# Two cross-attention layers on one core: layer 1's output projection placed inside the closing steps of its attention

**Profiler page.** The page is one execution under the profiler, slowest core; times in us unless marked ns, Lnnn a source line. Parts: engine busy times, 40 slices in busy tenths (PEclk is TensorE's granted clock), DMA queues, the critical chain, the costliest instruction groups (busy, mean ns, idle before and its releaser), DMA issues. The chain is left out here.

```text
span 1582.3 us, 31375 instructions
## 1 busy us (share of the span) xinstructions
PE 1396.8 (88%) x12780; PEld 877.3 (55%) x12780; DVE 866.5 (55%) x1535; ACT 698.0 (44%) x1335; POOL 511.6 (32%) x544
## 2 busy tenths in 40 slices
PE   3864998998989855899999999999999999999968
PEld 2432565565556542454455666666666666666653
DVE  5654677676776528542443554554454555454544
ACT  4442565665665543421122444444444444444441
POOL 5701566566565657001000111121111211212124
PEclk9996999999999868899999999999999999999979
DMA  6324443433423204302243232323232332322221
GB/s 208 88 72 99 97 115 99 117 98 97 126 70 84 56 21 142 120 2 107 94 156 79 65 103 65 95 65 103 65 93 47 75 80 51 103 66 65 58 89 63
DMA packets 123999, 138.33 MB, mean 87 GB/s; under 512 B 57296, under 2 KB 99792, under 8 KB 121808
## 3 DMA queue, kind: packets, MB, share of 16 engines
q1 hardware_dynamic: 123856, 136.33, 32.4%
HBM read 61.73 MB, written 20.87 MB: 52 GB/s over the span
## 5 line engine op out<-in xcount | busy, mean ns | idle before, releaser
L595 POOL TENSOR_TENSOR attn_probs<-attn_p,attn_probs 128x400 f16<-128x400 f32 (+1 forms) x288 | 284.2, 993 | 855.3 <-ACT attn_probs L1059 852.1
L1253 DVE TENSOR_REDUCE attn_nmax<-attn_p_max 100x1 f32<-100x722 f32 x256 | 231.8, 905 | 199.1 <-PE attn_p_max L839 196.9
L822 PE MATMUL attn_p_proj<-kv_w_v,attn_ctxT 128*128 128x512 f16 (+1 forms) x1152 | 264.3, 379 | 0.0
L817 PE MATMUL attn_p_proj<-attn_ctxT,kv_w_k 128*128 128x361 f16 x1536 | 249.1, 317 | 4.1 <-DVE attn_knat L1286 3.5
L1049 ACT ACTIVATE attn_p<-attn_p_sc,attn_score_bias 128x400 f32<-128x400 f32 x192 | 113.5, 591 | 291.5 <-PE attn_p_sc L868 291.4
L1059 ACT CAST attn_probs<-attn_p 128x400 f16<-128x400 f32 (+1 forms) x384 | 197.7, 517 | 0.0
L817 PEld LDWEIGHTS attn_p_proj<-attn_ctxT,kv_w_k 128*128 128x128 f16 x1536 | 144.5, 97 | 88.6 <-DVE attn_knat L1286 9.7
L1049 ACT ACTIVATE attn_p<-attn_p_sc 128x400 f32<-128x400 f32 x192 | 96.4, 502 | 189.4 <-PE attn_p_sc L864 178.9
L822 PEld LDWEIGHTS attn_p_proj<-kv_w_v,attn_ctxT 128*128 128x128 f16 (+1 forms) x1152 | 110.4, 101 | 111.0
L822 PE MATMUL attn_p_proj<-l_w_v,attn_ctxT 128*128 128x512 f16 (+1 forms) x576 | 142.2, 400 | 0.2 <-DVE attn_kscaled L1282 0.2
L817 PE MATMUL attn_p_proj<-attn_ctxT,l_w_k 128*128 128x361 f16 x768 | 132.8, 325 | 2.3 <-DVE attn_kscaled L1282 2.0
(11 more groups left out here) (195 smaller groups left out, 2468.0 us busy)
## 6 DMA issues: line engine op xcount, KB each, us to landing
kv_w<-attn_knat SPq DMA_DIRECT2D x128, 180.5 KB, 3.4
attn_kstack<-attn_knat SPq DMA_DIRECT2D x192, 90.2 KB, 2.2
ctx_turned<-attn_ctxT SPq DMA_DIRECT2D x8, 1444.0 KB, 8.8
attn_ctxT<-ctx_turned SPq DMA_DIRECT2D x8, 1444.0 KB, 7.9
attn_kstack_b<-attn_knat SPq DMA_DIRECT2D x64, 180.5 KB, 3.6
attn_c<-in_ctx_dram SPq DMA_DIRECT2D x40, 256.0 KB
rows_wo_w<-in_L_xattn_w_dram SPq DMA_DIRECT2D x8, 512.0 KB, 3.6
cols_w_w<-in_L_xattn_w_dram SPq DMA_DIRECT2D x4, 1024.0 KB, 5.6
```

Source lines behind the costliest of these rows:

```text
L595: eng.tensor_tensor(probs[:r, g % 2, 1, t, :HG * SQ], p32[:r, t % 3, :], probs[:r, g % 2, 0, t, :HG * SQ], ALU.subtract).then_inc(p_lo_mad ...
L817: last = pe.matmul(bank[:, :HALF], w_k[:, wa, k, c0 + m * P:c0 + (m + 1) * P], ctxT[:, cpar, ca, k, n * HALF:(n + 1) * HALF], **flags)
L822: last = pe.matmul(bank[:r, :], ctxT[:, cpar, ca, k, P * t:P * t + r], w_v[:, wa, k, c0:c0 + E], **flags)
L1253: dve.tensor_reduce(nmax[:SQ, hh:hh + 1], p_max[:SQ, :, :HALF], AX.XY, ALU.max, negate=True).then_inc(max_made, 1)
```

**Old kernel.**

| | us |
|---|---|
| median of 3 runs | 1586.68 (1583.17 to 1588.06) |
| profiled execution | 1584.04, of which the span is 1582.3 |
| TensorE busy in the span | 1396.8 (88%) |
| VectorE busy | 866.5 (55%) |
| ScalarE busy | 698.0 (44%) |
| GpSimd busy | 511.6 (32%) |
| mean granted TensorE clock | 0.952 of full |

**Computes.**

```python
def _L1_xattn_ref(q, k, v, Wq, Wk, Wv, Wfc, gamma, beta):
    residual = q                                  # layer 0's output, 8 x 100 x 512
    qh = (q @ Wq).reshape(b, sq, H, DK)           # H, DK = 16, 64
    kh = (k @ Wk).reshape(b, sk, H, DK)
    vh = (v @ Wv).reshape(b, sk, H, DV)
    attn = jnp.einsum('bqhd,bkhd->bhqk', qh / jnp.sqrt(jnp.float32(DK)), kh)
    attn = attn + gaussian_w
    weights = jax.nn.softmax(attn, axis=-1)
    out = jnp.einsum('bhqk,bkhd->bqhd', weights, vh).reshape(b, sq, H * DV)
    out = out @ Wfc + residual
    mu = jnp.mean(out, axis=-1, keepdims=True)
    var = jnp.mean((out - mu) ** 2, axis=-1, keepdims=True)
    out = (out - mu) * jax.lax.rsqrt(var + LN_EPS) * gamma + beta
    return out
```

**Modification.** The stage rows_fc is gone; the attention of layer 1 does its work. Six row tiles of the output have up to 128 rows (0 to 640 in five, then 640 to 700), and the last has the 100 rows of the last batch. Half a row tile is the 12 matmuls with one of the two halves of Wfc, which belong to the even and the odd units. In step 16 half a row tile stands behind each of slots 1 to 10. The row tile of 60 rows and the first half of the last one stand in step 17 behind the last product with the values, and the last half stands behind the last transposes. The accumulators are the banks of the projection and of the maxima. Residual, gamma and beta go where the context lay. The norm takes four full-width passes on VectorE for each row tile, and one power of a column on GpSimd; ScalarE has no part in it. The halves of Wfc are loaded and split in steps 14 and 15 (four slots each), the first into layer 0's output weights, the second into the columns of Wk that the even units use.

```diff
+CLOSING = [(P * T, P) for T in range(5)] + [(640, 60), (700, 100)]
...
+        self.close = {1 + i: divmod(i, 2) for i in range(10)} if layer == 1 else {}
...
+        def row_bank(T):
+            return (p_proj, p_max)[T // 2 % 2][:, T % 2, :]
+
         def next_tiles(s, j):
 
-            n = ET * len(next_weights)
-            first = (NSLOT - n) // 2 + 1
-            return [divmod(j - first, ET)] if isinstance(s, int) and s == U and first <= j < first + n else []
...
+            first = (NSLOT - ET) // 2 + 1
+            i = s - U if layer == 0 else s - (U - 2)
+            return [(i, j - first)] if 0 <= i < len(next_weights) and first <= j < first + ET else []
...
                 def unit(u, prep):
                     load_q(u, u % 2, u // 2)
+                    if u == U - 2:
+                        sp.wait_ge(proj_ready, NPROJ * u)
+                        load_next_weight(0)
+                    if u == U - 1:
+                        sp.wait_ge(next_lo_made, ET)
+                        load_next_weight(1)
...
-            load_next_weights(sp)
...
+                sp.wait_ge(next_lo_made, ET * len(next_weights))
+                for T in range(RT):
+                    if T == 5:
+                        sp.wait_ge(proj_ready, NPROJ * U)
+                        sp.dma_start(g_row, gain_d.partition_broadcast(P)).then_inc(g_loaded, 16)
+                        sp.dma_start(b_row, shift_d.partition_broadcast(P)).then_inc(b_loaded, 16)
+                    r0, r = CLOSING[T]
+                    sp.dma_start(res[T][:r], res_d[r0:r0 + r, :]).then_inc(res_loaded[T], 16)
+                for T, (r0, r) in enumerate(CLOSING):
+                    sp.wait_ge(rows_made, T + 1)
+                    sp.dma_start(out_d[r0:r0 + r, :], res[T][:r]).then_inc(rows_stored, 16)
...
+            def close_rows(T, half):
+
+                r0, r = CLOSING[T]
+                if T == 0 and half == 0:
+                    pe.wait_ge(next_lo_made, ET * len(next_weights))
+                    pe.wait_ge(proj_freed, NPROJ * U)
+                    pe.wait_ge(misc_freed, sl.misc_count(U - 1, ("out", 0)))
+                if T == 2 and half == 0:
+                    pe.wait_ge(max_made, U * NG * HG)
+                if T >= 4 and half == 0:
+                    pe.wait_ge(rows_summed, T - 3)
+                if T == RT - 1:
+                    pe.wait_ge(misc_freed, sl.misc_count(U + half, ("out", 0)))
+                _src, w_hi, w_lo = next_weights[half]
+                for k in range(ET):
+                    for i, (a, b) in enumerate(PARTS):
+                        last = pe.matmul(row_bank(T)[:r], outT[half][:, a, k, r0:r0 + r], (w_hi, w_lo)[b][:, k, :],
+                                         start=(half == 0 and k + i == 0), stop=(half == 1 and k == ET - 1 and i == 2))
+                if half == 1:
+                    last.then_inc(rows_ready, 1)
...
+                    if s == U and j in sl.close:
+                        close_rows(*sl.close[j])
+                    if layer == 1 and s == U + 1 and j == PV_T + HG - 1:
+                        close_rows(RT - 2, 0)
+                        close_rows(RT - 2, 1)
+                        close_rows(RT - 1, 0)
+                    if layer == 1 and s == U + 1 and j == sl.out_t:
+                        close_rows(RT - 1, 1)
...
+            def sum_rows(T):
+                r = CLOSING[T][1]
+                dve.wait_ge(rows_ready, T + 1)
+                dve.wait_ge(res_loaded[T], 16)
+                dve.scalar_tensor_tensor(res[T][:r], row_bank(T)[:r], 1.0 / WS, res[T][:r], ALU.mult, ALU.add).then_inc(rows_summed, 1)
+                dve.wait_ge(rows_summed, T + 1)
+                dve.bn_stats(row_stats[:r, T, :], res[T][:r]).then_inc(row_stats_made, 1)
+                dve.wait_ge(row_stats_made, T + 1)
+                dve.bn_aggr(row_mv[:r, T, :], row_stats[:r, T, :]).then_inc(row_mv_made, 1)
+                dve.wait_ge(row_mv_made, T + 1)
+                dve.tensor_scalar(row_rstd[:r, T:T + 1], row_mv[:r, T, 1:2], last_eps, None, ALU.add).then_inc(row_var_made, 1)
+                dve.wait_ge(g_loaded, 16)
+                dve.scalar_tensor_tensor(res[T][:r], res[T][:r], row_mv[:r, T, 0:1], g_row[:r], ALU.subtract, ALU.mult).then_inc(rows_centred, 1)
+
+            def finish_rows(T):
+                r = CLOSING[T][1]
+                dve.wait_ge(rows_centred, T + 1)
+                dve.wait_ge(row_rstd_made, T + 1)
+                dve.wait_ge(b_loaded, 16)
+                dve.scalar_tensor_tensor(res[T][:r], res[T][:r], row_rstd[:r, T:T + 1], b_row[:r], ALU.mult, ALU.add).then_inc(rows_made, 1)
...
+                    if s == U and sl.close.get(j - 1, (0, 0))[1] == 1:
+                        T = sl.close[j - 1][0]
+                        if T >= 1:
+                            finish_rows(T - 1)
+                        sum_rows(T)
+                    if layer == 1 and s == U + 1 and j == PV_T + HG:
+                        finish_rows(RT - 3)
+                        sum_rows(RT - 2)
+                    if layer == 1 and s == U + 1 and j == sl.out_t + 1:
+                        finish_rows(RT - 2)
+                        sum_rows(RT - 1)
+                        finish_rows(RT - 1)
...
+            def row_rstds(T):
+                r = CLOSING[T][1]
+                pool.wait_ge(row_var_made, T + 1)
+                pool.tensor_tensor(row_rstd[:r, T:T + 1], row_rstd[:r, T:T + 1], row_power[:r, :], ALU.pow).then_inc(row_rstd_made, 1)
+
             def out_lo(s):
...
                     if outs and j == sl.out_t - 1:
                         out_lo(s)
+                    if s == U and sl.close.get(j - 1, (0, 0))[1] == 1:
+                        row_rstds(sl.close[j - 1][0])
+                    if layer == 1 and s == U + 1 and j == PV_T + HG:
+                        row_rstds(RT - 2)
+                    if layer == 1 and s == U + 1 and j == sl.out_t + 1:
+                        row_rstds(RT - 1)
...
-                g_row, b_row = keep1.sb("g_row", [P, E]), keep1.sb("b_row", [P, E])
-                rows_stage(nc, "rows_fc", ident16, x2_d, w=w_fc, lhs=o1_parts, norm=(1e-6, g_row, b_row), store=out_rows,
-                           vectors=[(g_row, gamma), (b_row, beta)])
```

More of the change, by code:

```diff
@@ L429, in attention @@
 def attention(nc, layer, ctx_d, ctxT_d, q_d, w_k, w_v, kb_col, vb_row, ident, ident16, eps, score_bias, outT,
-              next_weights, queries, room=None, opening=None):
+              next_weights, queries, room=None, opening=None, closing=None):
     sl = Slots(layer)
@@ L487, in attention @@
         oparts = late("oparts", [P, 2, E], F16)
-        next_w32 = [ctxT[:, i].rearrange("p a k s -> p (a k s)")[:, :2 * ET * E].bitcast(F32).rearrange("p (k n) -> p k n", n=E)
-                    for i in range(len(next_weights))]
-        next_loaded, next_hi_made = sc.sem("next_loaded"), sc.sem("next_hi_made")
+        ctx_room = [ctxT[:, i].rearrange("p a k s -> p (a k s)") for i in range(2)]
+        next_w32 = ctx_room[0][:, :2 * ET * E].bitcast(F32).rearrange("p (k n) -> p k n", n=E)
+        next_loaded = [sc.sem(f"next_loaded{i}") for i in range(len(next_weights))]
+        next_hi_made, next_lo_made = sc.sem("next_hi_made"), sc.sem("next_lo_made")
         if layer == 0:
@@ L558, in attention @@
         ctxT_moved = [sc.sem(f"ctxT_moved{i}") for i in range(2)]
+        if layer == 1:
+            res_d, out_d, gain_d, shift_d, last_eps = closing
+            at_row = lambda i, n: ctx_room[i][:, 2 * E * n:2 * E * (n + 1)].bitcast(F32)
+            res = [at_row(0, T) for T in range(5)] + [at_row(1, T) for T in range(2)]
+            g_row, b_row = at_row(1, 2), at_row(1, 3)
+            row_stats, row_mv = sc.sb("row_stats", [P, RT, 6]), sc.sb("row_mv", [P, RT, 2])
+            row_rstd, row_power = sc.sb("row_rstd", [P, RT]), sc.sb("row_power", [P, 1])
+            res_loaded = [sc.sem(f"res_loaded{T}") for T in range(RT)]
+            (g_loaded, b_loaded, rows_ready, rows_summed, row_stats_made, row_mv_made, row_var_made, row_rstd_made, rows_centred,
+             rows_made, rows_stored) = (sc.sem(n) for n in (
+                 "g_loaded", "b_loaded", "rows_ready", "rows_summed", "row_stats_made", "row_mv_made", "row_var_made",
+                 "row_rstd_made", "rows_centred", "rows_made", "rows_stored"))
         if layer == 0:
@@ L646, in load_q, with load_next_weight @@
                     sp.dma_start(qstack[1][:DK, par], part(1)).then_inc(q_loaded[par], 16)
+            def load_next_weight(i):
+                sp.dma_start(next_w32, next_weights[i][0]).then_inc(next_loaded[i], 16)
             def queries_stored():
@@ L775, in _ @@
                     sp.wait_ge(ctxT_moved[i], 16 * (B // 2))
-            load_next_weights(sp)
+                sp.wait_ge(proj_ready, NPROJ * U)
+                load_next_weight(0)
+            else:
+                sp.wait_ge(next_lo_made, ET * len(next_weights))
```

(25 more changed lines are left out.)

**After the run.** The kernel needs nearly the same time, 0.46% less.

| | before | changed |
|---|---|---|
| median of 7 runs, us | 1585.31 (1580.54 to 1588.06) | 1574.93 (1574.13 to 1580.36) |
| ratio, 95% interval | | 0.9954 (0.9938 to 0.9970) |
| profiled execution, span, us | 1582.3 | 1577.9 |

The change is faster by 0.46%, some 7.3 us of 1585, where 14.2 us were forecast. The two medians are 10.4 us apart, but the runs of either kernel spread over 6 us and more, so I go by the ratio and its interval. The median itself lies in the forecast range; the ratio, taken on 1586.68, gives 1579.4 us, above the range.

The account below looks back on a forecast made before the run. TensorE was taken to bound the kernel up to 1506 us. Behind that, matmuls (11.5, 3, about 36), stalls (3, 2.5) and tail (5.5) made 61.5 us instead of 76.3; with 0.5 for the split, 1572.5 us, range 1568.5 to 1577.5.

Parts of the forecast that it names:

- forecast range: Whole kernel: 1568.5 to 1577.5 us around a predicted 1572.5 us.
- The direction and its cause: Steps 16 and 17: projection matmuls moved there fill TensorE's idle and low-clock time; chance of faster 0.94.
- The size: Behind 1506 us: 61.5 us instead of 76.3, 14.8 less, or 14.3 with the weight split's cost.
- matmul work of TensorE at full clock: Behind 1506 us: step 16's own matmuls 11.5 us, step 17's 3, the output projection about 36.
- lost by a half clock: Behind 1506 us: the sum took full clock for all matmuls and held 0 us for a lower one.
- TensorE's waits: Stalls of 3 us where step 16 starts and 2.5 before the last 12 matmuls.
- from the last matmul to the end: Behind the projection: four VectorE passes and one power, then 2.7 us of store and end; 5.5 us in all.
- split, in steps 14 and 15: Weight split moved beside VectorE, busy 11.83 us of 22, and ScalarE, busy 11.34; cost put at 0.5 us.
- Two of the waits: Start of step 16, 3 us; before the last 12 matmuls, 2.5, GpSimd taking a power ahead of its 1.15 us pass.
- The step that failed most: Between step 16's end and the last product with the values: the list of stalls named none there.
- The tail: End of kernel: 5.5 us, of which 2.7 store and end; ScalarE's and GpSimd's full row passes go.
- The strongest case against: Clock doesn't recover in step 16, projection at 1.2 GHz throughout: 36 us more, some 1608; chance of slower 0.02.

**Why the prediction was half right.**

**The direction and its cause held.** The prediction said that TensorE is idle or slow in the last two steps of layer 1's attention, and that the output projection, put there, is hidden in part. That is what made the kernel faster. TensorE was busy 15.02 of 22 us at a clock of 0.77 in step 16, and with the projection there 37.68 of 40 at 0.96. With all of the projection put back behind the attention's last transposes, and everything else of the change kept, the kernel took 0.9991 of the time before (0.9977 to 1.0006), against 0.9954 (0.9938 to 0.9970) and, measured again, 0.9940 (0.9920 to 0.9960) with it inside: the interleaving is the cause of the gain.

**The size did not.** 14.3 us were forecast; by the ratio 7.3 came. The forecast was a sum of what TensorE does and waits for behind 1506 us, where step 16 begins to leave it idle. From the point that answers to 1506 us of the kernel before (9.14 us behind the start of the output copy of step 15, so 1509.58 in the trace after) to the end of the span the forecast was 61.5 us, and the trace has 68.3. Ahead of it, steps 14 and 15 grew by 2.35 us where 0.5 was forecast. Term by term, in us:

| | forecast | trace |
|---|---|---|
| matmul work of TensorE at full clock | 50.5 | 49.6 |
| lost by a half clock | 0 | 2.9 |
| TensorE's waits | 5.5 | 8.3 |
| from the last matmul to the end | 5.5 | 7.5 |
| split, in steps 14 and 15 | 0.5 | 2.35 |

The trace's waits are 5.0, 1.4 and 0.7 us and the 1.2 us of the 2.0 at the start of step 16 that lie behind the chosen point; its first line is what remains of 68.3 when the next three are taken off. The 2.9 is 1.7 for the first 12 matmuls of the projection (4.28 us instead of 2.59) and 1.2 for the 72 small matmuls behind the 5.0 us wait (3.39 us from the first start to the last, 2.18 at full clock). With both of the causes below removed, the trace has no half clock before its last matmul, and the same remainder, 49.6.

Two of the waits were foreseen, and where they were said to be: 2.0 us at the start of step 16 (3 forecast), and 1.4 and 0.7 us ahead of the last 12 matmuls (2.5 forecast), where GpSimd's power of a column stood ahead of its pass, as the prediction said.

**The step that failed most: no wait was put between the end of step 16 and the last product with the values.** The longest wait stood there, between the two that were foreseen, and was not in the sum. The kernel before has a wait of 1.7 us for the same product in its trace:

```profile
PE attn_p_pv L895 <- DVE attn_probs L595: 1.7, 1, 1.7
```

So the sum could have had a wait there. The rest came with the change. In slot 11 of step 16 VectorE had the finishing of one row tile and the sums of the next ahead of the last low half of the probabilities, because the diff puts them inside the loop over slots and that low half comes behind the loop. TensorE waited 5.0 us for a pass of 0.56 us. With the low half put first, and nothing else changed, the wait was 2.0 us, and VectorE could start on the next row tile 9.7 us behind its copy of the product with the values in slot 11, where it had been 13.9 and 15.0 us (two traces of the changed kernel). It was 9.7 again with the split's passes left out as well. It could have been read from the diff: every line that VectorE gets in slot 11 was there, and whether TensorE needs what stands behind them is the question that the sum never asked.

**The clock was taken as full all through.** The sum had nothing for it, and gave no reason. In both traces of the changed kernel it went to half behind the 5.0 us wait, for 3.4 us in one and 6.8 in the other, and so it did when only the split's passes were left out; in the two kernels with the low half put first (with the split and without) it stayed at 1.00 there. With the whole projection behind the attention the wait was 2.0 us as well, TensorE had been busy only 18.48 of 24 us in step 16, and the clock did fall behind it: the length of the wait alone doesn't decide it. Behind the 2.0 us wait for the maxima at the start of step 16 it fell in both traces of the changed kernel too (the first 12 matmuls took 4.28 us and the next 2.59), but not in every run: in the two kernels with the low half put first it didn't, though nothing that was changed in them lies ahead of that point, but for the split's passes in one. Where it falls there is luck. The Trainium skill, "TensorE: Matmul & The Clock Gate", in "What's actually happening", says that the clock is set by how busy TensorE has been recently; by that rule a wait can cost more than its own length, and the traces agree. The wait's extra 3.0 us (5.0 against the 2.0 that stay) cost 4.2 us in one trace and 5.3 in the other.

**The split was sized from busy shares.** The prediction took VectorE at 11.83 of 22 us and ScalarE at 11.34 as room enough. But VectorE waits in order for ScalarE's half (1.16 us idle), then runs the split's pass, and the evacuation behind it is what TensorE needs. With the split's passes left out and the loads kept (the output is then not the reference's, and only the time is used), steps 14 and 15 took 86.1 us, as before the change, and not 88.4; the loads cost nothing.

**The tail was undersized.** From the start of the last row tile's sum to the end of VectorE's last pass it is 3.7 us (1570.42 to 1574.16), where I had 2.8; and from there to the end of the span 3.7 us, where the kernel before had 2.7 behind its last GpSimd pass (1579.64 to 1582.3). Before, the last tile had 32 rows, and its store 64 KB; now it has 100 rows and 200 KB. That this is what makes the end longer wasn't tried alone.

**The strongest case against did not come.** A projection at half clock all through would have cost 36 us; the clock was at half for 3.4 us at a time, and for 6.8 once in the second trace.

**With both causes removed the size is the forecast one, partly by luck.** With the low half put first and the split's passes left out the kernel took 0.9902 of the time before (0.9886 to 0.9919); the forecast amounted to 0.991. Its closing stretch, from VectorE's copy of the output in step 13 to the end, is 157.6 us, 8.3 below the changed kernel's 165.9: 4.2 by the order, 2.35 by the split, and 1.7 because the clock stayed at full at the start of step 16, which neither edit touches. The total agrees, not each term: the 2.0 us wait and the longer tail are still there, and the foreseen waits and the matmuls were shorter than forecast. What is open is smaller: that stretch of two traces each went from 172.0 to 167.3 us on average, 4.7 us, while the two ratios of the changed kernel stand for 7.3 and 9.5 us. The lower ends of their intervals (0.9970 and 0.9960) are 4.8 and 6.3 us. The part of the program that both kernels share ended between 1406.9 and 1413.1 us in eight traces, so two traces each are too few to close this.

**What to carry to other kernels.**

When work is moved into the idle time of one engine, write out for each slot what every other engine now does *in order*, and find the result that the next slot waits for: put that first and the moved work's passes behind it. Here two dependencies on VectorE cost 4.2 to 5.3 and 2.35 us, while its busy share was near half. Price a new wait of TensorE above its length, because the clock may fall behind it; and compare such changes from a landmark near the change, since the start of this kernel, up to step 2 of layer 1, varied by 6 us over eight executions, while the steps from there to step 13 took 473.4 us in each.

**What the runs showed of the hardware.**

- Passes of VectorE took 1.8 to 2.4 times as long while GpSimd ran one: the finishing of a row tile took 1.44 us against 0.74, the last low half 0.99 against 0.56, a pass of the split 1.60 against 0.68. Each time GpSimd was running a tensor-tensor operation that had started first (for the split's, one of 1.16 us that started at 1493.74). The Trainium skill, "SBUF — State Buffer", in "Who interferes with whom", says that a VectorE instruction with two inputs in SBUF contends with a GpSimd instruction that reads SBUF; these passes have two such inputs, and the numbers agree. Where GpSimd's operation began second, VectorE lost nothing: the finishing of a row tile that started at 1557.64 kept its 0.75 us, and the operation of GpSimd behind it took 1.07 us, where the same one took 0.61 at 1462.70.
- The same program, on the same inputs, had a low clock at the start of step 16 in one run and not in another, behind the same wait of 2.0 us (both traces of the changed kernel, the one with the split's passes left out and the one with the projection put back had it; the two with the low half put first didn't, and up to that point their program is that of the others, but for the split in one). Behind the 5.0 us wait and in the last 12 matmuls the clock differed between the two traces of the changed kernel, and that moved the closing stretch by 2.8 us.
